# Second layer's attention rewritten with key-major scores in four 32-row groups

### What does this kernel compute?

```python
def rmsnorm(x, w):
    return x * jax.lax.rsqrt(jnp.mean(jnp.square(x), axis=-1, keepdims=True) + 1e-6) * w
# what layer 1's attention computes, as the kernel's arrays name it
kv_in = concat([ctx, x], axis=tokens)                  # 256 keys
q = x @ q_w + q_b ; k = kv_in @ kv_w[:, 0::2] + k_b ; v = kv_in @ kv_w[:, 1::2] + v_b
scores = (q_head . k_head) / 16 ; masked context keys get a large negative number
x1 = x + softmax(scores) @ v @ out_w + out_b           # 16 heads of 16 channels
n  = rmsnorm(x1, postnorm_w)                           # what the layer's MLP reads
```

### What was edited?

`narrow_attention` and the class that described its cases go; layer 1 gets `attention1`, built as layer 0's is. Heads are taken in four groups of 32 rows (two heads each), so the query blocks are 2 x 2 tiles instead of 16, made by ScalarE from the projection with the scale of 1/16 and the bias. The maxima come from reduced-float32 query-major scores, with the mask added by a one-row matmul; the key-major scores are plain float32 over 32 rows, and the maxima are subtracted by a bfloat16 matmul over 32 rows. The mask of the context keys is the bias of the exponential. The values have a column of ones, which gives the sum, and the values' bias is added when they are evacuated. Queries and keys are projected for two sequences at a time. Every job has its own place in the order of the engines (`AT1`, in units of one sequence), and all but the key-major scores share a ring of four PSUM banks.

```diff
+AT1 = {
+    "x_T": (-4.74,),
+    "x_T_a": (-5.23,),
+    "query": (-3.58,),
+    "query_a": (-4.1,),
+    "round_q": (-3.28,),
+    "key": (-3.54, -3.4),
+    "key_a": (-4.06, -4.04),
+    "round_k": (-3.14,),
+    "value": (-2.32,),
+    "values": (-2.38,),
+    "rows": (-3.3, -2.91, -2.87, -2.6, -2.47, -2.4, -2.33, -2.33),
+    "maximum": (-3.85, -3.18, -3.05, -2.88, -2.88, -2.88, -2.88, -2.88),
+    "parts": (-2.87,),
+    "neg_T": (-2.02,),
+    "neg_T_a": (-2.51,),
+    "score": (-1.98, -1.37),
+    "exponents": (-2.48, -2.36, -2.35, -2.27, -2.03, -1.51, -1.51, -1.51),
+    "context": (-0.91,),
+    "slots": (-1.29,),
+    "untangle": (-0.55,),
+    "share": (-0.92,),
+    "context_T": (-0.36,),
+    "turned_T": (-0.61,),
+    "out": (-0,),
+    "residual": (-0.01,),
+    "added": (-0.36,),
+    "square": (-0.26,),
+    "root": (1,),
+    "scaled": (0.92,),
+    "normed": (2.15,),
+    "normed_a": (1.84,),
+}
+
+
+    steps = []
+    for stage, at in AT1.items():
+        for u in range(0, B, 2 if stage in GROUP_STAGES1 else 1):
+            job = u // 2 if stage in GROUP_STAGES1 else u
+            for part, t in enumerate(at):
+                steps.append((u + t, stage, job, part) if len(at) > 1 else (u + t, stage, job))
+    return Order([step[1:] for step in sorted(steps, key=lambda step: step[0])])
...
+    KEYS = 2 * S
...
+        x_T = sb("x_T", [P, 2, 2, 2, S])
+        blocks = sb("blocks", [P, 2, 2, 2, 2, S])
+        blocks_round = sb("blocks_round", [P, 2, 2, 2, 2, S], F32R)
+        K = sb("K", [P, 2, 2, 2, 2, S])
+        K_round = sb("K_round", [P, 2, 2, 2, 2, S], F32R)
+        V = sb("V", [P, 2, 2, H, SLOT])
+        neg_max = sb("neg_max", [P, 2, 4, 4])
+        neg_parts = sb("neg_parts", [P, P], BF16)
+        neg_T = sb("neg_T", [P, 2, S], BF16)
+        PT = sb("PT", [P, 2, 2, 4, BANK])
+        slots = sb("slots", [P, BANK])
+        rden = sb("rden", [P, H, 1])
...
+        banks = [ctx.enter_context(nc.psum_tensor(f"l1_psum{i}", [P, BANK], F32)) for i in range(8)]
+        score_banks = banks[0:4]
+        work = Ring(banks[4:8], [sem(f"work{i}_full") for i in range(4)], [sem(f"work{i}_free") for i in range(4)],
+                    order.place("x_T", "query", "key", "value", "rows", "neg_T", "context", "untangle", "context_T", "out",
+                                "normed"))
...
+            pool.wait_ge(mask_loaded, 32)
+            pool.tensor_scalar(out=mask_row[:, :, :], in0=mask_row_int[:, :, :], scalar1=0.0, scalar2=NEG,
+                               op0=ALU.is_equal, op1=ALU.mult).then_inc(masks_made, 1)
+            pool.tensor_scalar(out=mask_col[:, :], in0=mask_int[:, :], scalar1=0.0, scalar2=NEG,
+                               op0=ALU.is_equal, op1=ALU.mult).then_inc(masks_made, 1)
+            def round_q(n):
+                emptied(pool, "query", n)
+                if n >= 2:
+                    filled(pool, "rows", 2 * (n - 2) + 1, 7)
+                pool.tensor_copy(blocks_round[:, n % 2, :, :, :, :], blocks[:, n % 2, :, :, :, :]).then_inc(q_rounded, 1)
+            def round_k(n):
+                emptied(pool, "key", n, 0)
+                emptied(pool, "key", n, 1)
+                if n >= 2:
+                    filled(pool, "rows", 2 * (n - 2) + 1, 7)
+                pool.tensor_copy(K_round[:, n % 2, :, :, :, :], K[:, n % 2, :, :, :, :]).then_inc(k_rounded, 1)
...
+            def query(n):
+                emptied(pe, "x_T", n)
+                bank, full = claim("query", n)
+                for t in range(2):
+                    for k in range(2):
+                        last = pe.matmul(of_pair(bank)[:, t, :, :], c.w["l1_wq"][:, k, t * P:(t + 1) * P],
+                                         x_T[:, n % 2, k, :, :], start=(k == 0), stop=(k == 1))
+                last.then_inc(full, 1)
...
+            def key(n, t):
+                pe.wait_ge(ctx_loaded[n // 2], 32)
+                emptied(pe, "x_T", n)
+                bank, full = claim("key", n, t)
+                for half, source in enumerate(sources(n)):
+                    for k in range(2):
+                        last = pe.matmul(of_pair(bank)[:, half, :, :], c.w["l1_wk"][:, k, t * P:(t + 1) * P],
+                                         source[:, k, :, :], start=(k == 0), stop=(k == 1))
+                last.then_inc(full, 1)
+            def value(u):
+                pe.wait_ge(ctx_loaded[u // 4], 32)
+                emptied(pe, "x_T", u // 2)
+                bank, full = claim("value", u)
+                for half, source in enumerate(sources(u // 2)):
+                    for k in range(2):
+                        last = pe.matmul(bank[:, half * D:(half + 1) * D], source[:, k, u % 2, :], c.w["l1_wv"][:, k, :],
+                                         start=(k == 0), stop=(k == 1))
+                last.then_inc(full, 1)
+            def rows(u, i):
+                t, g = i // 4, i % 4
+                n, b = u // 2, u % 2
+                at = slice(32 * g, 32 * g + 32)
+                if u == 0 and i == 0:
+                    pe.wait_ge(masks_made, 1)
+                if i == 0:
+                    pe.wait_ge(q_rounded, n + 1)
+                    pe.wait_ge(k_rounded, n + 1)
+                bank, full = claim("rows", u, i)
+                for e in range(2):
+                    out = bank[:, e * KEYS:(e + 1) * KEYS]
+                    pe.matmul(out, blocks_round[at, n % 2, t, e, b, :], K_round[at, n % 2, t, b, :, :],
+                              start=True, stop=False, tile_position=(32 * g, 0))
+                    last = pe.matmul(out[:, 0:S], c.ones_bf[32 * g:32 * g + 1, :], mask_row[32 * g:32 * g + 1, u, :],
+                                     start=False, stop=True, tile_position=(32 * g, 0))
+                last.then_inc(full, 1)
...
+            def score(u, half):
+                n, b = u // 2, u % 2
+                if half == 0:
+                    emptied(pe, "query", n)
+                    emptied(pe, "key", n, 0)
+                    emptied(pe, "key", n, 1)
+                    emptied(pe, "neg_T", u)
+                if u or half:
+                    pe.wait_ge(exp_done, 4 * (2 * u + half))
+                for e in range(2):
+                    for t in range(2):
+                        m = 2 * e + t
+                        for g in range(4):
+                            at = slice(32 * g, 32 * g + 32)
+                            pe.matmul(score_banks[g][:, m * S:(m + 1) * S], K[at, n % 2, t, b, half, :],
+                                      blocks[at, n % 2, t, e, b, :], start=True, stop=False, tile_position=(32 * g, 0))
+                        for g in range(4):
+                            at = slice(32 * g, 32 * g + 32)
+                            last = pe.matmul(score_banks[g][:, m * S:(m + 1) * S],
+                                             c.select8[at, m:m + 1].to_broadcast([32, P]), neg_T[at, u % 2, :],
+                                             start=False, stop=True, tile_position=(32 * g, 0))
+                last.then_inc(score_full, 1)
+            def context(u):
+                emptied(pe, "value", u)
+                pe.wait_ge(exp_done, 8 * u + 8)
+                bank, full = claim("context", u)
+                for e in range(2):
+                    for t in range(2):
+                        m = 2 * e + t
+                        for half in range(2):
+                            for g in range(4):
+                                last = pe.matmul(bank[g * SLOT:(g + 1) * SLOT, m * S:(m + 1) * S],
+                                                 V[:, u % 2, half, 8 * t + 2 * g + e, :],
+                                                 PT[:, u % 2, half, g, m * S:(m + 1) * S],
+                                                 start=(half == 0), stop=(half == 1))
+                last.then_inc(full, 1)
+            def untangle(u):
+                emptied(pe, "context", u)
+                bank, full = claim("untangle", u)
+                for m in range(4):
+                    last = pe.transpose(bank[:, m * P:(m + 1) * P], slots[:, m * S:(m + 1) * S], c.ident[:, :])
+                last.then_inc(full, 1)
...
+            def query(n):
+                bank, full, free, k = work("query", n)
+                act.wait_ge(full, k + 1)
+                if n >= 2:
+                    act.wait_ge(score_full, 4 * (n - 2) + 4)
+                    act.wait_ge(q_rounded, n - 1)
+                for t in range(2):
+                    for e in range(2):
+                        last = act.activation(blocks[:, n % 2, t, e, :, :],
+                                              bank[:, t * D:(t + 1) * D].rearrange("p (b s) -> p b s", b=2), ACT.Identity,
+                                              bias=q_bias[:, t, e:e + 1], scale=q_scale[:, e:e + 1])
+                last.then_inc(free, 1)
+            def key(n, t):
+                bank, full, free, k = work("key", n, t)
+                act.wait_ge(full, k + 1)
```

(71 more changed lines are left out.)

930 lines of the change are left out of this document (184 added, 746 removed), and 2 rows, old and new, of the table COLUMNS.

### What did one profiled run look like?

The page is one execution under the profiler, slowest core; times in us unless marked ns, Lnnn a source line. Parts: engine busy times, 40 slices in busy tenths (PEclk is TensorE's granted clock), DMA queues, the critical chain, the costliest instruction groups (busy, mean ns, idle before and its releaser), DMA issues. The chain is left out here.

```text
span 2569.3 us, 48101 instructions
## 1 busy us (share of the span) xinstructions
PE 2321.6 (90%) x17760; PEld 1850.0 (72%) x17760; DVE 1490.4 (58%) x2850; ACT 1270.9 (49%) x3796; POOL 765.1 (30%) x755
## 2 busy tenths in 40 slices
PE   5999967989887969999999999999999697999878
PEld 3666635666565858888888888888887584776667
DVE  4778635565554136666666676666666107999920
ACT  3777632333343224444444554444444217999921
POOL 4343204343343043211020232111101205677620
PEclk8999988999998989999999999999999898999989
DMA  3000000000001020000000000000000201000000
GB/s 117 14 18 6 2 3 9 5 6 6 4 3 34 1 70 21 28 15 28 15 28 16 15 28 22 21 24 10 1 1 5 94 1 51 2 2 2 2 9 25
DMA packets 33438, 49.11 MB, mean 19 GB/s; under 512 B 2513, under 2 KB 21969, under 8 KB 32337
## 3 DMA queue, kind: packets, MB, share of 16 engines
q1 hardware_dynamic: 33234, 46.36, 5.7%
HBM read 44.26 MB, written 2.10 MB: 18 GB/s over the span
## 5 line engine op out<-in xcount | busy, mean ns | idle before, releaser
L1726 ACT ACTIVATE l_probs<-l_s_psum,l_neg_max 128x129 f32<-128x129 f32 x512 | 181.4, 367 | 266.9 <-DVE l_neg_max L1777 266.9
L1799 DVE TENSOR_TENSOR x<-x,l_o_psum 128x512 f32<-128x512 f32 x256 | 175.9, 687 | 185.6 <-PE l_o_psum L1680 183.5
L2717 ACT ACTIVATE l_probs<-l_probs,l_neg_max 128x128 f32<-128x128 f32 x512 | 210.6, 530 | 0.0
L1566 POOL TENSOR_TENSOR l_head_w_high<-l_head_raw,one 128x768 fp32r<-128x768 f32 x32 | 46.9, 1467 | 515.1 <-PE l_o_psum L1680 515.1
L417 ACT ACTIVATE l_mlp_hT<-l_mlp_psum,cols 128x512 f32<-128x512 f32 x112 | 77.2, 689 | 236.7 <-PE l_mlp_psum L180 236.6
L2280 DVE TENSOR_REDUCE l_neg_max<-l_psum 128x2 f32<-128x512 f32 x256 | 164.4, 682 | 46.9 <-PE l_psum L2076 46.8
L2548 POOL TENSOR_TENSOR l_probs<-l_probs,l_mask_add 128x512 f32<-128x512 f32 x128 | 162.0, 1287 | 85.4 <-DVE l_probs L2774 85.4
L1711 ACT ACTIVATE l_KT<-l_k_psum,cols 128x512 f32<-128x512 f32 x128 | 88.0, 688 | 195.5 <-PE l_k_psum L180 195.5
L443 DVE TENSOR_TENSOR x<-x,l_mlp_psum 128x256 f32<-128x256 f32 x48 | 20.2, 421 | 275.5 <-PE l_mlp_psum L403 275.5
L1680 PE MATMUL l_o_psum<-l_head_w_high,l_context_low 128*128 128x256 f32 x512 | 154.9, 303 | 8.8 <-DVE l_context_low L1782 8.8
L2215 ACT ACTIVATE l_PT<-l_psum 128x512 f32<-128x512 f32 x256 | 132.1, 603 | 55.3 <-PE l_psum L2104 52.7
(11 more groups left out here) (272 smaller groups left out, 6636.9 us busy)
## 6 DMA issues: line engine op xcount, KB each, us to landing
l_head_raw<-in_l_heads SPq DMA_DIRECT2D x32, 384.0 KB, 3.0
l_w<-in_l_w SPq DMA_DIRECT2D x4, 1024.0 KB, 8.5
l_value_raw<-in_l_values SPq DMA_DIRECT2D x8, 512.0 KB, 3.3
l_value_rows<-in_l_rows SPq DMA_DIRECT2D x8, 512.0 KB, 5.1
l_x_in<-in_x_T SPq DMA_DIRECT2D x16, 128.0 KB, 2.1
l_x_in<-in_ctx_T SPq DMA_DIRECT2D x16, 128.0 KB, 2.5
l_ctx_in<-in_ctx_T SPq DMA_DIRECT2D x16, 128.0 KB, 2.1
values<-in_l_w SPq DMA_DIRECT2D x2, 1024.0 KB, 5.9
```

Source lines behind the costliest of these rows:

```text
L1726: last = act.activation(probs[:, i, :], scores[:, i // 2, i % 2, :], ACT.Exp, bias=neg_max[:, i:i + 1], scale=1.0, accum_out=den[:, i:i + 1])
L1799: dve.tensor_tensor(out=x, in0=x, in1=o_bank[:, :], op=ALU.add).then_inc(o_free, 1)
L2717: last = act.activation(p, p, ACT.Exp, bias=neg_max[:, s % SCORES3, m:m + 1], scale=1.0, accum_out=den[:, u % 2, 4 * r + m:4 * r + m + 1])
```

### What were the times without the change?

| | |
|---|---|
| median time | 2582.67 us |
| profiled execution | 2571.04 us, span 2569.3 us |
| TensorE busy | 2321.6 us (90% of the span) |
| layer 1's attention, from its load to its last norm | about 385 to 803 us of the span |
| stretch 440 to 740 us inside it | TensorE busy 268.8, weight loads 182.6, VectorE 170.7, ScalarE 115.5, GpSimd 118.1 us |
| longest TensorE waits in that stretch | transposes of line 1056 on VectorE's line 1307: 18.8 us; values of line 923 on ScalarE's line 1115: 10.3 us |
| other TensorE groups in that stretch (busy, in all) | products with the low halves, line 180: 38.9 and 38.6 us; context, line 1031: 40.9 us; projections, lines 912, 918, 923 and 1064: 81.9 us; fp32 transposes: 23.5 us; maxima transposed, line 976: 2.8 us |

### What was predicted before the run?

The prediction took TensorE to bound layer 1's attention: 16 sequences x 9.2 = 147 us less, about 15 us back for the deeper pipeline's start and end, so 132 us less in all: 2450 us, range 2420 to 2485.

### Faster or slower?

The edit saved 5.4% of the run time.

The changed kernel takes 2442.76 us (median of four runs, 2440.89 to 2448.24) where the kernel before takes 2581.67 us in the same comparison: a ratio of 0.9464, 95% interval 0.9441 to 0.9487, or about 139 us less. The profiled execution has a span of 2446.2 us.

A forecast was written before the change was run, and what follows sets the result against it.

The forecast's parts named there:

- TensorE bounds layer 1's attention: Layer 1's attention: TensorE, busy 268.8 of 300 us, was taken to set the 25 us a sequence.
- 6.4 to 8.2 were forecast: Layer 1's TensorE groups: sum falls by 9.3 to 11.9 us a sequence, counted at 0.69 for overlap: 6.4 to 8.2 us.
- 2 forecast: TensorE's serial waits in layer 1's tail, 18.8 and 10.3 us, should mostly vanish: about 2 us a sequence.
- 15 to 16.5 forecast: Layer 1's attention: time a sequence after the change, down from 25 us.
- The added work: Layer 1's new query-major, mask and float32 score matmuls and subtractions, at layer 0's prices: 8.3 to 10.9 us a sequence.
- The 10 to 15 us charged for filling and draining a deeper pipeline: Layer 1's start and end: a pipeline some seven sequences deep costs 10 to 15 us.
- The road to a slower kernel: Layer 1: four-bank ring and eight maxima make engines take turns, 27 us a sequence, about 2630 us; chance of slower 0.03.

### Why the prediction came out right, and the step in it that was wrong

The forecast was 2450 us in a range of 2420 to 2485; 2442.76 us was measured. The number held, and so did most terms, but one step on the way did not: that TensorE's work alone set the pace before.

- **The main cause** is that TensorE now has less work in layer 1's attention and an order of jobs in which that counts. The new work alone gives little: in the old list of stages the kernel took 2558.70 us, 22 us less than before; with every job in its own place it took 2442.76 us, another 116 us less. The new order with the old work was not run. The attention's length went from 433.7 us to 402.5 and then to 297.2 us.

- **The step that failed: "TensorE bounds layer 1's attention", read from its 90% of busy time.** The prediction took this engine's work for what sets the period of 25 us. With two of the three score products left out, the kernel before took 2580.26 us, a ratio of 1.0002, though they had been busy for 77.5 us in 12 sequences. TensorE only came earlier to a wait for VectorE (18.8 us became 35.4 us in 300 us), and its granted clock fell from 1.00 to 0.90, so that the instructions that were left took longer: over the layer's attention its busy time fell by 31.5 us and its idle time rose by 29.9 us. What ties the period to 25 us there reads, in the program, as a loop: query blocks on VectorE, scores, maxima, the next projections, the next blocks. No run broke that loop alone, so this reading is argued and not shown.

- **In the new order the same reading is right.** Issuing the float32 score matmuls twice cost 32 us, all of it as busy time, with idle time unchanged at 36 us. Leaving out the mask matmuls of the maxima took 21.0 us off its busy time and 19.1 us off the attention's length, where the same kind of cut changed nothing in the old order. A busy share of 90% was no bound for one kernel and one of 95% was for the other; only taking work out told them apart.

- **What the order is worth.** With the old list, the same 3634 instructions of TensorE had 55.3 us more idle time and 50.0 us more busy time, at a granted clock of 0.74 instead of 0.95. So the order was paid for twice: as waiting, and as work at the lower level of the clock (1.2 GHz). That the waits are what lowered the clock is not shown: in one period of that trace it fell ahead of the longest wait, behind waits of 0.25 and 0.26 us, and the next four matmuls took 2.08 us instead of 1.13. Moving one job of the old list ahead of the longest wait gave 43 us back; in the trace it was 38.3 us, 27.9 of them idle time. Of the 67.0 us that were left in the trace, 39.6 are busy time at the lower clock and 27.4 idle time at other places. The old list was carried over to the new jobs by hand, so 116 us is the price of that list and not of every list without own places.

- **The four row groups must overlap for the price to hold.** With the groups one after another the kernel took 2680.59 us, slower than before the change. Four groups' matmuls and subtractions take 0.34 us together and 1.00 us one group after the other, both at a clock of 1.00; that is an estimated 85 of the 238 us lost, and the rest goes with the clock, which fell to 0.63. The Trainium skill, TensorE: Matmul & The Clock Gate, section "Why this matters for your kernels", says that a matmul of 32 rows alone takes as long as one of 128 and that the gain is in the tiles running at the same time. The trace agrees with the gain, 0.34 us for 1.00 us; no run here has a matmul of 32 rows beside the same one of 128.

- **The terms.** TensorE's busy time fell from 22.4 to 15.7 us a sequence (6.4 to 8.2 were forecast) and its idle time from 2.6 to 0.8 us (2 forecast). The period is 16.5 us, at the edge of the 15 to 16.5 forecast. The added work was underpriced: the groups of the query-major scores, masks, key-major scores and subtractions sum to 12.7 us a sequence, not 8.3 to 10.9, most of it in the query-major scores (3.9 us, not 2.8) and the masks (2.9 us, not 1 to 1.6). The context's group fell from 3.4 to 2.0 us, which was not forecast and hid part of this. The 10 to 15 us charged for filling and draining a deeper pipeline never came: beyond 16 periods the attention took 33 us both before (433.7 - 16 x 25) and after (297.2 - 16 x 16.5). The sum counted on a period of 15.8 us; 0.7 us more in 16 sequences are 11 us, which stand against the 15 us of the fill. That the total came within 8 us is in part luck, as these errors cancelled, and it says nothing for the step that failed.

- **Busy time of a row is not its price.** The mask matmuls show 182 ns each and 2.9 us a sequence; leaving them out gained 12 us between the medians, or 19.1 us in the trace: 0.8 to 1.2 us for each of 16 sequences.

- **The road to a slower kernel,** in which the four-bank ring makes all engines take turns, did not happen: the largest of TensorE's waits sums to 10.1 us in 12 sequences.

### What carries over to other kernels?

A TensorE that is busy 90% of a stretch may still follow a loop through another engine; take some of its work away, or add some, before pricing a change by it. When work is taken out of a pipeline, look for the wait that the engine will now come to earlier, and change the order with it. A better order can give back more than the waits themselves: here 10.4 of 38.3 us at one wait, and 50.0 of 105.3 us for the whole order, were busy time of the same instructions, with a higher granted clock. Price instructions that overlap by what a run without them saves, not by the busy time of their row.

### What did the runs show of the hardware?

A busy TensorE is not always granted the upper level of its clock. With one row group at a time it was busy 199.66 of 200 us, with no wait on another engine, at a mean granted clock of 0.63, while the changed kernel, busy 189.84 of 200 us with its groups overlapping, had 1.00. In the run with one group at a time the clock fell in the middle of these matmuls: it was 1.00 from 484.2 to 485.8 us and 0.50 from 486.5 to 488.5 us, and TensorE was busy throughout both. Why it fell is open.
